# Output projection and quantised layer computed inside the sparse attention's program

**Profile.** The page is one execution under the profiler, slowest core; times in us unless marked ns, Lnnn a source line. Parts: engine busy times, 40 slices in busy tenths (PEclk is TensorE's granted clock), DMA queues, the critical chain, the costliest instruction groups (busy, mean ns, idle before and its releaser), DMA issues. The chain is left out here.

```text
span 4203.3 us, 54734 instructions
## 1 busy us (share of the span) xinstructions
PE 3310.3 (79%) x18066; PEld 2465.3 (59%) x18066; DVE 2442.6 (58%) x5558; ACT 1774.5 (42%) x3621; POOL 1927.0 (46%) x2825
## 2 busy tenths in 40 slices
PE   4530699999980769969997899999968665976994
PEld 3420455555540758858886455555547565975894
DVE  5779468888877744444443667666642484235221
ACT  3689258888886422202221333333313221431321
POOL 5547257777776134311212455555422254555223
PEclk7555799999995977859998999999979766985997
DMA  4210211111000510022301000000025203841443
GB/s 104 53 37 22 56 24 24 24 30 25 16 16 15 174 47 23 9 69 69 93 27 40 6 14 14 14 14 14 12 64 167 65 23 94 237 136 60 146 138 87
DMA packets 295319, 241.87 MB, mean 58 GB/s; under 512 B 135030, under 2 KB 256651, under 8 KB 294475
## 3 DMA queue, kind: packets, MB, share of 16 engines
q1 hardware_dynamic: 244624, 187.24, 16.2%
q10 hardware_dynamic: 39664, 29.10, 2.3%
q0 software_dynamic: 10752, 22.03, 1.9%
HBM read 159.97 MB, written 77.91 MB: 57 GB/s over the span
## 5 line engine op out<-in xcount | busy, mean ns | idle before, releaser
L571 ACT ACTIVATE l0a_junk<-l0a_ax,l0a_mid 128x768 bf16<-128x768 f32 x424 | 393.1, 929 | 112.0 <-POOL l0a_mid L314 89.8
L1131 ACT ACTIVATE l2a_prob<-l2a_ps_s 128x512 f32<-128x512 f32 x384 | 208.7, 595 | 413.1 <-PE l2a_ps_s L1020 413.1
L687 DVE TENSOR_SCALAR_CACHE_REDUCE l0a_junk<-l0a_ax,l0a_mid 128x768 bf16<-128x768 f32 x344 | 335.4, 1008 | 26.7 <-POOL l0a_mid L314 19.8
L912 POOL TENSOR_TENSOR l2a_total<-l2a_total,l2a_prob 128x512 f32<-128x512 f32 x192 | 240.8, 1279 | 144.7 <-ACT l2a_prob L1131 144.6
L1178 DVE TENSOR_REDUCE l2a_nmax<-l2a_ps_m 128x1 fp32r<-128x512 f32 x384 | 243.6, 676 | 89.2 <-PE l2a_ps_m L999 88.1
L654 DVE TENSOR_REDUCE l0a_nmax<-l0a_ps_m 128x2 fp32r<-128x1024 f32 x192 | 234.2, 1220 | 57.0 <-PE l0a_ps_m L427 56.8
L459 PE MATMUL l0a_ps_o<-l0a_prob,l0a_v 128*64 128x512 f32 x768 | 213.4, 635 | 39.7 <-ACT l0a_outT L559 39.7
L289 POOL TENSOR_TENSOR l0a_total<-l0a_total,l0a_prob 128x1024 f32<-128x1024 f32 x96 | 228.3, 2378 | 15.0 <-ACT l0a_prob L552 14.4
L552 ACT ACTIVATE l0a_prob<-l0a_ps_s 128x1024 f32<-128x1024 f32 x192 | 193.8, 1009 | 70.4 <-PE l0a_ps_s L448 70.4
L912 POOL TENSOR_TENSOR l2a_total<-l2a_prob 128x512 f32<-128x512 f32 x96 | 120.8, 1280 | 220.3 <-ACT l2a_prob L1131 220.3
L1032 PE MATMUL l2a_ps_o<-l2a_prob,l2a_v 128*64 128x512 f32 x768 | 206.5, 617 | 1.3 <-DVE l2a_att L1194 1.0
(11 more groups left out here) (722 smaller groups left out, 9671.2 us busy)
## 6 DMA issues: line engine op xcount, KB each, us to landing
l3m_w<-in_L_attn_W_dram SPq DMA_DIRECT2D x24, 576.0 KB, 3.9
d_l0a_att<-l0a_o SPq DMA_DIRECT2D x8, 1536.0 KB, 5.4
l0o_a<-d_l0a_att SPq DMA_DIRECT2D x7, 1536.0 KB, 7.6
l3m_w<-in_L_attn_W_dram SPq DMA_DIRECT2D x24, 384.0 KB, 4.6
l3m_w<-in_L_attn_W_dram SPq DMA_DIRECT2D x48, 192.0 KB, 5.6
l4m_w<-in_L_ffn_wo_dram SPq DMA_DIRECT2D x16, 576.0 KB, 3.9
l0a_shift<-l0a_nmax SPq DMA_DIRECT2D x384, 0.5 KB, 2.0
d_l_xs<-l1f_zeros ACTq DMA_DIRECT2D x1, 6144.0 KB, 22.0
```

The lines of the kernel that those rows point to most:

```text
L571: return act.activation(junk[:, t], ax[:, b % 2, t, :], ACT.Sign, bias=mid[:, b % 2, t:t + 1], scale=-1.0, accum_out=cnt[:, b % 2, t:t + 1])
L687: return dve.tensor_scalar(junk[:, t], ax[:, b % 2, t, :], mid[:, b % 2, t:t + 1], None, ALU.is_ge, ALU.add, accum_out=cnt[:, b % 2, t:t + 1])
L912: pool.tensor_tensor(to, pr[:, 0, :] if k == 1 else to, pr[:, k, :], ALU.add).then_inc(s_sum, 1)
L1131: act.activation(prob[:, j % 2, head, t, :], ps_s[:, head], ACT.Exp).then_inc(s_p, 1)
```

**Starting point.**

| what | value |
|---|---|
| three runs | 4190.84, 4191.0, 4197.12 us |
| profiled execution | 4205.08 us, span 4203.3 us |
| busy over the span | PE 3310.3, DVE 2442.6, ACT 1774.5, POOL 1927.0 us |
| 1240 to 1282 us, end of the attention, batch 6's rounds | PE 28.10, DVE 24.02, ACT 30.62, POOL 27.30 us of 42; granted clock 0.86 |
| 1282 to 1362 us, rounds of batch 7 | PE 0.00, DVE 69.72, ACT 56.28, POOL 58.52 us of 80; granted clock 0.50 |
| 1400 to 1440 us, output program | PE 35.1, DVE 33.2, ACT 20.5, POOL 5.2 us of 40; granted clock 1.00 |

**Computes.**

```python
def _sparsify(x, sparsity):
    thr = jnp.quantile(jnp.abs(x), sparsity, axis=-1, keepdims=True)
    return jnp.where(jnp.abs(x) >= thr, x, 0.0)
...
attn = jax.nn.softmax(dots, axis=-1)
out = jnp.einsum('bhij,bhjd->bhid', attn, v)
out = out.transpose(0, 2, 1, 3).reshape(b, n, HEADS * DIM_HEAD)          # 12 * 64 = 768
out = jnp.einsum('bne,de->bnd', _sparsify(out, sparsity), _ternary(w_out)) + b_out
...
x_int8 = jnp.clip(jnp.round(x_flat / ACT_SCALE), -128, 127).astype(jnp.int8)
acc_i32 = jnp.matmul(x_int8, weight_t, preferred_element_type=jnp.int32)
out = acc_i32.astype(jnp.float32) * jnp.float32(EFF_SCALE) + bias
...
h = h + _L0_attn_ref(_layernorm(h, axis=-1), ...)
h = h + _L0_ffn_ref(_layernorm(h, axis=-1), L0_ffn_weight_t, L0_ffn_bias)
```

**Change tried.**

`output_quant_stage` is gone and its steps stand in the attention's program, which takes four more arguments. Its inputs lie in buffers of the attention that are done with (`reloaded`, `size`, `xs`, `result`, `q8`). Batches 0 to 5 are still stored and loaded back; batches 6 and 7 are cut in place and neither stored nor loaded. All eight rounds of batch 6 now stand ahead of batch 7's 24. In each of the last 28 rounds every engine also does its part of one tile of a finished batch (`output_step`): batch 0 in the last four rounds of batch 6, batches 1 to 6 in the 24 rounds of batch 7; batch 7 follows behind. In batch 7's rounds ScalarE counts three tiles and VectorE one, where both had two. The adding of the output bias and of the residual moves from VectorE to GpSimd, except for the very last residual. The steps of PE for the quantised product (`turn_q`, `product_q`) and ScalarE's `copy_a` and `copy_q` are as they were.

```diff
-def sparse_attention_stage(nc, A, name, xh_d, xl_d, w_d, att_d, thr_d, sparsity):
+def sparse_attention_stage(nc, A, name, xh_d, xl_d, w_d, att_d, thr_d, sparsity, wo_d, bias, h_in, h_out):
...
+        with ExitStack() as attending:
+            hq, lq, hk, lk = (attending.enter_context(nc.sbuf_tensor(f"{name}_{n}", [P, 3, S], F32R))
+                              for n in ("hq", "lq", "hk", "lk"))
+            shift = attending.enter_context(nc.sbuf_tensor(f"{name}_shift", [P, 2, S], F32R))
+        done_hq, done_hk, done_lq, done_lk = (st.sb(f"done_{n}", [P, 3 * S])[:] for n in ("hq", "hk", "lq", "lk"))
+        done_shift = st.sb("done_shift", [P, 2 * S])[:]
+        reloaded = [done_v[0]] + [r[:, 0:TB * INNER].rearrange("p (t f) -> p t f", t=TB) for r in done_prob]
+        size = [done_hq.rearrange("p (t f) -> p t f", t=2), done_hk.rearrange("p (t f) -> p t f", t=2)]
+        xs = [r.rearrange("p (t d) -> p t d", t=TB) for r in (done_prob[0][:, TB * INNER:TB * INNER + TB * D],
+                                                              done_prob[1][:, TB * INNER:TB * INNER + TB * D],
+                                                              done_lk[:, TB * D:2 * TB * D])]
+        y = done_lk[:, 0:TB * D].rearrange("p (t d) -> p t d", t=TB)
+        result = done_lq.rearrange("p (u t d) -> p u t d", u=2, t=TB)
+        q8 = done_shift[:, 0:TB * D // 2].bitcast(BF16).rearrange("p (t d) -> p t d", t=TB)
+        qT = outT[0:KP].bitcast(BF16).rearrange("p (k s) -> p k s", k=KC)
+        aT = [total[:, u].rearrange("p h s -> p (h s)")[:, 0:INNER] for u in range(2)]
+        ps_t = [b.rearrange("p u s -> p (u s)") for b in (ps_p[:], ps_m[:])]
+        ps_y, ps_z = (b.rearrange("p u (t f) -> p (u t) f", f=256) for b in (ps_s[:], ps_o[:]))
+        ps_q = ps_o[0:KP].rearrange("p u s -> p (u s)")[:, 0:S].bitcast(BF16).rearrange("p (k s) -> p k s", k=KC)
+
+        def source(b):
+
+            return reloaded[b % NA] if b < KEPT else o[:, b % 2]
...
+        def magnitude(b, i):
+
+            if b >= KEPT:
+                return ax[:, b % 2, i]
+            return done_v[1][:, i] if b % 2 else size[i // 2][:, i % 2]
+
+        def threshold(b, i):
+            return tho[:, b, i:i + 1] if b < KEPT else lo[:, b % 2, i:i + 1]
...
+                sp.dma_start(Wo[:], wo_d).then_inc(s_ow, 16)
+                sp.dma_start(bo[:], bias.partition_broadcast(P)).then_inc(s_ow, 16)
+                sp.dma_start(w8[:], A["L0_ffn_weight_t"].rearrange("(c p) n -> p c n", p=KP)).then_inc(s_ow, 16)
+                sp.dma_start(bq[:], A["L0_ffn_bias"].partition_broadcast(P)).then_inc(s_ow, 16)
...
-                store_thresholds(B - 2)
-                store(B - 1)
-                store_thresholds(B - 1)
+                sp.wait_ge(s_pv, NPAIR * (B - 1))
+                load_output(0)
+                sp.wait_ge(s_sd, NJ - 1)
+                load_output(1)
+                load_residual(0)
+                sp.wait_ge(s_st, 8 * NJ)
+                load_residual(2)
+                sp.wait_ge(s_pv, NJ)
+                sp.wait_ge(s_sum, 3 * NJ)
+                load_output(2)
+                load_residual(1)
+                for b in range(NA, KEPT):
+                    sp.wait_ge(s_t, (b - NA + 1) * TB)
+                    load_output(b)
+                for b in range(B):
+                    sp.wait_ge(s_fin, b + 1)
+                    sp.dma_start(ho[b], result[:, b % 2]).then_inc(s_oout[b % 2], 16)
+                    if b + NA < B:
+                        load_residual(b + NA)
                 for u in range(2):
-                    sp.wait_ge(s_out[u], B // 2 * 16)
...
-                def halve_last(t, i):
+                def halve_last(i):
 
                     u = (B - 1) % 2
-                    at = slice(t, t + 1)
-                    counted, moved = ((s_ca2, s_mid2), (s_ca3, s_mid3))[t - 2]
-                    pool.wait_ge(counted, i + 1)
-                    c.link(pool.tensor_scalar(take[:, u, at], cnt[:, u, at], w["nK"][:], wide[:, u, at], ALU.is_le, ALU.mult))
-                    c.link(pool.tensor_scalar(lo[:, u, at], lo[:, u, at], take[:, u, at], None, ALU.add))
+                    at = slice(1, TB)
+                    now, then = (wide, half) if i % 2 == 0 else (half, wide)
+                    pool.wait_ge(s_ca2, i + 1)
+                    c.link(pool.tensor_scalar(take[:, u, at], cnt[:, u, at], w["nK"][:], None, ALU.is_le))
+                    c.link(pool.tensor_tensor(take[:, u, at], take[:, u, at], now[:, u, at], ALU.mult))
+                    c.link(pool.tensor_tensor(lo[:, u, at], lo[:, u, at], take[:, u, at], ALU.add))
                     if i < SPLITS - 1:
-                        c.link(pool.tensor_scalar(mid[:, u, at], wide[:, u, at], 0.5, lo[:, u, at], ALU.mult, ALU.add))
-                        pool.sem_inc(moved, 1)
-                        c.mark(pool.tensor_scalar(wide[:, u, at], wide[:, u, at], 0.5, None, ALU.mult))
-
+                        pool.tensor_tensor(mid[:, u, at], lo[:, u, at], then[:, u, at], ALU.add).then_inc(s_mid2, 1)
+                        c.mark(pool.tensor_scalar(now[:, u, at], then[:, u, at], 0.5, None, ALU.mult))
+                    else:
+                        pool.sem_inc(s_lastlo, 1)
+
+                def root(b):
+                    pool.wait_ge(s_var, b + 1)
+                    pool.tensor_tensor(rstd[:, b % 2], veps[:, b % 2], mhalf[:], ALU.pow).then_inc(s_root, 1)
+
+                def add_bias(b):
+                    x = xs[b % NA]
+                    pool.wait_ge(s_lx[b % NA], 16 * (b // NA + 1))
+                    pool.tensor_tensor(x, x, bcast(bo[:].unsqueeze(1), [P, TB, D]), ALU.add).then_inc(s_xb, 1)
+
+                def add_residual(b):
+                    pool.wait_ge(s_zc, b + 1)
+                    pool.tensor_tensor(result[:, b % 2], result[:, b % 2], xs[b % NA], ALU.add).then_inc(s_fin, 1)
+
+                def output_step(b, t):
+
+                    if t == 1 and b >= 1:
+                        root(b - 1)
+                    if t == 2 and b < B:
+                        add_bias(b)
+                    if t == 3 and b >= 2:
+                        add_residual(b - 2)
...
+                pool.wait_ge(s_ow, 64)
+                for i in range(NQ - LAG, NQ):
                     halve(B - 2, i)
-                begin(B - 1)
+                    if i == NQ - 1:
+                        begin(B - 1)
+                    if i >= NQ - TB:
+                        output_step(0, i - NQ + TB)
                 for i in range(SPLITS):
-                    if i < LAG // 2:
-                        halve(B - 2, NQ - LAG // 2 + i)
-                    for t in (2, 3):
-                        halve_last(t, i)
-                u = (B - 1) % 2
-                c.wait()
-                pool.wait_ge(s_thr[u], (B - 1) // 2 * 16)
-                pool.tensor_scalar(thr[:, u, 2:TB], lo[:, u, 2:TB], 1.0, None, ALU.mult).then_inc(s_thrp, 1)
+                    halve_last(i)
+                    output_step(1 + i // TB, i % TB)
+                for b in (B - 1, B):
+                    for t in range(TB):
+                        output_step(b, t)
...
+                def turn_output(b, t):
+                    m = b * TB + t
+                    pe.wait_ge(s_cut, m + 1)
+                    if m >= 2:
+                        pe.wait_ge(s_tc, m - 1)
+                    for k in range(C):
+                        i = pe.transpose(ps_t[m % 2][:, k * P:(k + 1) * P], source(b)[:, t, k * P:(k + 1) * P], ident[:])
+                    i.then_inc(s_t, 1)
+
+                def project(b, t):
+                    m = b * TB + t
+                    pe.wait_ge(s_tc, m + 1)
+                    if t == 0 and b >= 1:
+                        pe.wait_ge(s_x2, b)
+                    for k in range(C):
+                        i = pe.matmul(ps_y[:, t, 0:D], aT[m % 2][:, k * P:(k + 1) * P], Wo[:, k, :],
+                                      start=(k == 0), stop=(k == C - 1))
...
+                pe.wait_ge(s_nm, TB * NJ)
+                pe.wait_ge(s_o, NJ)
+                pe.wait_ge(s_ow, 64)
+                turn_output(0, 0)
+                for b in range(B):
+                    for t in range(TB):
+                        if t == 0 and b >= 2:
+                            product_q(b - 2)
+                        if t + 1 < TB:
+                            turn_output(b, t + 1)
+                        elif b + 1 < B - 1:
+                            turn_output(b + 1, 0)
+                        if t == 3 and b >= 1:
+                            turn_q(b - 1)
+                        project(b, t)
+                        if t == 3 and b == B - 2:
+                            turn_output(B - 1, 0)
+                product_q(B - 2)
+                turn_q(B - 1)
+                product_q(B - 1)
...
                 def count_last(i):
-                    for t, moved, counted in ((2, s_mid2, s_ca2), (3, s_mid3, s_ca3)):
```

(227 more changed lines are left out.)

216 lines of the change are left out of this document (1 added, 215 removed).

**Outcome.** Change in run time: -1.0%.

The changed kernel takes 4153.22 us (median of four runs, 4144.6 to 4167.45) against 4192.82 us (four runs) for the kernel before. The ratio is 0.9896, 95% interval 0.9865 to 0.9927: it is faster, by 39.6 us between the medians; the interval of the ratio allows 31 to 57 us. The profiled execution took 4161.54 us, span 4159.8 us, 43.5 us less than the span before.

What follows compares the result with a forecast made beforehand. ScalarE was taken as the limit, at 5.3 us a round with coupling. From 1282 us, 5 + 17 + 1 + 127 + 28 make 178 us against 216: 38 saved, 37 taken, so 4154 us, range 4138 to 4176.

Steps and rivals of the forecast that it cites:

- The sum: From 1282 us to the last store: 178 us against 216, so 38 saved, of which 37 were taken.
- the seam: Before batch 7's rounds: 5 us for first four cuts and magnitudes, 17 for four batch 6 rounds, 1 to begin batch 7.
- the tail: After the 24 rounds: batch 7's cut, projection, normalising, quantised product and store, put at 28 us.
- The round: Each of batch 7's 24 rounds with output work laid in: 5.3 us, 127 us in all.
- coupling: Allowance in batch 7's rounds that takes ScalarE's 4.8 us of work to 5.3 us a round.
- The magnitudes: ScalarE's share in a round of batch 7: half of a 1.48 us magnitude, within its 4.8 us.
- The limit: In batch 7's rounds ScalarE limits with 4.8 us, against 4.6 for VectorE and 2.9 to 5.4 for TensorE.
- The way to a slower kernel: TensorE at 0.50 clock, its steps following ScalarE's copy: 7.7 us rounds, 58 us more, 4212 us; chance of slower 0.04.

**Why the forecast of 4154 us was right, and which of its steps missed.**

**The main cause.** The gain is overlap. In the kernel before, the halving of the last batch held the chip for 81 us in which TensorE did nothing, and the output program came behind it, for 135 us. The changed kernel lays seven of the eight batches' output work into the last 28 halving rounds. With all of the change kept but the output steps put behind the rounds, the stretch from the start of the last halving to the last store is 222.6 us instead of 146.9, and the kernel is 0.57% slower than the one before (interval 0.33 to 0.82%) instead of 1.04% faster: between these two the interleaving is worth 76 us by the traces and some 68 by the ratios. Part of that makes good what the rest of the change costs. Without the overlap, the last store came 25.7 us later than in the kernel before: all eight rounds of batch 6 ahead of batch 7's cost 19, the 24 rounds with three counts on ScalarE instead of two cost 18 (98 us against 80), and the output work in the same program, without a start of its own and without the reloads of two batches, gave back some 11 (125 against 136, counted from ScalarE's last count). So the merging did save something, and less than the new order and split cost. How much of the 11 was the start and how much the reloads was not tried.

**The sum.** The forecast laid out the stretch from 1282.4 us to the last store as 23 us for the seam, batch 6's last four rounds and the start of batch 7, 127 for 24 rounds and 28 for the tail, 178 in all against 216 before. The trace shows 21.2, 114.2 and 32.7, together 168.1. So 48.0 us were saved there and not 38: 13 less in the rounds and 2 less in the seam than forecast, and 5 more in the tail, misses that partly cancel.

**The round was mis-sized.** It was put at 5.3 us, from 4.8 us of ScalarE's work and half a microsecond for coupling. It took 114.2 / 24 = 4.76 us. ScalarE was busy for 99.6 us of them, 4.15 a round and not 4.8. The shortest rounds of the changed kernel, and all those with the output steps taken out, take 4.1 us, three counts and GpSimd's move of `mid` one after the other. The copies fit into the time in which ScalarE waits for that move. The magnitudes were charged to every round, half of one each; eight of the 24 rounds take one, for the last eight rounds work on batches 5 and 6, and no reloaded batch is left to prepare.

**The limit was named only half.** The forecast took ScalarE as the limit and gave VectorE 4.6 us of work a round. The trace has VectorE busy for 107.8 of 114 us, 4.5 a round, and ScalarE for 99.6; some 11 us of VectorE's are steps held up by GpSimd's adds, of which the last section tells. With one of ScalarE's three counts of each round left out the stretch was 2.8 us shorter, with VectorE's one count left out 6.0, with both left out 18.4; one count moved from ScalarE to VectorE lengthened it by 17.8. Two chains of almost the same length bound the rounds, and they are tied: ScalarE's copy of the quantised tile waits for TensorE's transposes and those for VectorE's quantising. The split of three tiles on ScalarE and one on VectorE is therefore part of the gain, though not all of it: with two and two the kernel was still 0.55% faster than the one before (0.34 to 0.77%), against 1.04%.

**The tail was taken too short**, at 28 us, with no term for what the adds on GpSimd do to VectorE. It took 32.7 us. The timeline of the changed kernel's tail shows one such hold (start, length, engine, line):

```profile
1427.39 1.81 POOL L421 TENSOR_TENSOR l0a_prob<-l0a_prob,l0a_bo 128x768 f32<-128x768 f32 x1
1427.45 4.24 DVE L113 TENSOR_SCALAR l0a_done_lk<-l0a_prob,l0a_mv,l0a_rstd 128x192 f32<-128x192 f32 x4 [0.27 <-POOL l0a_rstd L416]
...
1429.16 1.84 POOL L425 TENSOR_TENSOR l0a_done_lq<-l0a_done_lq,l0a_done_lk 128x768 f32<-128x768 f32 x1
```

Four normalising operations that take 1.24 us undisturbed took 4.24 beside two GpSimd adds. With both adds back on VectorE the tail was 29.8 us. The other 1.8 us over the forecast stay open.

**What the rest of the kernel gave back.** The next program begins 47.7 us earlier (1454.5 against 1502.2 us), but the profiled span is only 43.5 us shorter. That program lasted 351 us before and 358 after, with the same instructions. Its window in the changed kernel (busy us of TensorE's matmuls, of its weight loads, of VectorE, ScalarE and GpSimd, each with its number of instructions, then granted clock, DMA share, GB/s):

```profile
1454.00:1812.00 358.00, 308.51 (x1992) 280.42 (x1992) 158.60 (x370) 82.45 (x160) 125.23 (x115) 0.75 0.07 21
```

In the kernel with VectorE's count left out it lasted 339:

```profile
1446.00:1785.00 339.00, 295.03 (x1992) 267.81 (x1992) 157.49 (x370) 82.39 (x160) 126.19 (x115) 0.79 0.08 22
```

TensorE is busy for most of it, and the granted clock is 0.79 in the short one and 0.75 in the long one. Between the profiles this program spreads over some 20 us, which is of the size of the spread among the runs of the changed kernel (4144.6 to 4167.45 us). That the median fell within a microsecond of the forecast is therefore partly luck: 10 us more were saved in the stretch than forecast, and the median of the whole kernel shows 39.6 of the 48.0. The interval of the ratio, 31 to 57 us, holds the 48.0 too, so that something was given back is seen in the one pair of profiles and not shown by the times. What makes the clock fall in one execution and not in the next was not tried.

**The way to a slower kernel** was that TensorE would stay at the 0.50 clock with its steps in line with ScalarE's, at 7.7 us a round. It did not come: the clock was granted at 0.93 over the 24 rounds, with TensorE busy for 70% of them (3.3 us a round), and its steps ran beside the counts.

**What to carry to other kernels.**

Where a serial search holds some engines and leaves others idle, work of the next stage can be laid into its rounds one tile at a time, and each round's price is then near the longest engine's sum, not the sum of all (here 4.76 us, with VectorE busy for 4.5 and ScalarE for 4.15). Before placing it, add up every engine's work for a round, count only the rounds in which a step really stands, and move the split of the search until the two longest agree; then a saving on one alone is worth little (2.8 and 6.0 us here) and on both a lot (18.4 us). Work moved to GpSimd to relieve VectorE is not free for VectorE: count what its large operations hold up. And compare with the order that would be used without the overlap: an experiment that takes the overlap out and keeps a split chosen for it overstates the gain, here 76 us against 48.

**What the runs showed of the hardware that was not expected.**

A GpSimd addition of 128x768 fp32 values (1.81 us) held up a VectorE operation on 128x1 values until it was done, and the wait appears in that operation's own length, not as idle time. From the timeline of the changed kernel:

```profile
1337.56 1.82 POOL L421 TENSOR_TENSOR l0a_done_lk<-l0a_done_lk,l0a_bo 128x768 f32<-128x768 f32 x1
...
1337.76 1.64 DVE L897 SCALAR_TENSOR_TENSOR l0a_take<-l0a_cnt,l0a_K,l0a_wide 128x1 f32<-128x1 f32 x1
```

Both end at 1339.4 us; undisturbed the second takes 0.22 us. It goes the other way too: in the 24 rounds GpSimd's first step of the move took up to 1.80 us, and 0.30 to 0.31 us with no output work beside it. The longest began beside two VectorE cuts and ended 0.1 us after them:

```profile
1399.09 1.94 DVE L915 SCALAR_TENSOR_TENSOR l0a_o<-l0a_ax,l0a_lo,l0a_o 128x768 f32<-128x768 f32 x2
...
1399.32 1.79 POOL L405 TENSOR_SCALAR l0a_take<-l0a_cnt,l0a_nK 128x3 f32<-128x3 f32 x1 [0.74 <-ACT l0a_junk L732]
```

The Trainium skill states this in "SBUF — State Buffer", section "Who interferes with whom": the two engines share a pair of ports, a VectorE instruction with two inputs in SBUF contends with a GpSimd instruction that reads SBUF, and so do those in a two-port mode. By that, the take was to be held up, and the trace agrees: 1.64 us beside the add, and a mean of 689 ns that fell to 220 when the adds left GpSimd.
